# Order of work in the first expert layer of a small language-model tower: weight splits, routing and biases at its start, sums and projections at its end

**Profiler page.** The page is one execution under the profiler, slowest core; times in us unless marked ns, Lnnn a source line. Parts: engine busy times, 40 slices in busy tenths (PEclk is TensorE's granted clock), DMA queues, the critical chain, the costliest instruction groups (busy, mean ns, idle before and its releaser), DMA issues.

```text
span 657.8 us, 12627 instructions
## 1 busy us (share of the span) xinstructions
PE 568.1 (86%) x4907; PEld 468.8 (71%) x4907; DVE 392.3 (60%) x1112; ACT 320.5 (49%) x618; POOL 227.6 (35%) x302
## 2 busy tenths in 40 slices
PE   3367899999999999889791689999866999999996
PEld 2355687888887887679671568888664889788885
DVE  2446677777777767602844246776578734555664
ACT  2144645444545544424341437767303543777773
POOL 9970122121112111131105337466511200346652
PEclk9869999999999999999986779999986999999999
DMA  5225455544455545000000053223000000433221
GB/s 170 71 62 137 98 128 131 133 107 97 102 121 134 129 107 136 28 3 1 1 8 0 1 153 108 69 85 120 17 1 0 1 1 1 129 101 93 93 68 32
DMA packets 29359, 48.97 MB, mean 74 GB/s; under 512 B 5201, under 2 KB 18457, under 8 KB 29250
## 3 DMA queue, kind: packets, MB, share of 16 engines
q1 hardware_dynamic: 29300, 48.17, 28.4%
HBM read 21.87 MB, written 1.12 MB: 35 GB/s over the span
## 4 chain that ended last, share of the span: by engine, by line
PE 57%; POOL 16%; issue 11%; DVE 9%; ACT 5%; DMA 2%; POOLq 0%; SPq 0%; DVEq 0%; ACTq 0%
PE bank L1329 11%; PE bank L1288 7%; PE bank L1233 6%; PE bank L1234 6%; PE bank L1235 6%; PE bank L1314 5%; PE bank L1315 5%; PE bank L1584 4%; POOL arena L669 4%; POOL arena_r L572 4%; ACT arena_r L824 2%; POOL arena_r L657 2%; ACT bank L820 1%; DVE ln L893 1%; POOL w_hi L644 1%
## 5 line engine op out<-in xcount | busy, mean ns | idle before, releaser
L1042 DVE TENSOR_TENSOR arena_r<-bank,arena_r 128x512 fp32r<-128x512 f32 (+2 forms) x160 | 93.3, 585 | 85.2 <-ACT arena_r L824 84.0
L933 DVE CUSTOM_DVE_ANT_0 arena<-bank,arena 128x128 f32<-128x128 f32 (+3 forms) x128 | 62.9, 491 | 33.3 <-PE bank L1288 20.0
L1288 PE MATMUL bank<-arena_r 128*128 128x512 f32 (+1 forms) x192 | 76.6, 400 | 2.4 <-DVE max_part L935 1.3
L776 ACT ACTIVATE arena<-bank 128x512 f32<-128x512 f32 (+3 forms) x120 | 54.9, 469 | 44.9 <-PE bank L1315 43.1
L820 ACT ACTIVATE bank<-bank,b 128x512 f32<-128x512 f32 (+2 forms) x96 | 48.6, 525 | 52.3 <-PE bank L1235 52.2
L1233 PE MATMUL bank<-arena_r,qk_lo 128*128 128x512 f32 (+2 forms) x160 | 58.1, 363 | 17.1 <-issue 16.8
L1314 PE MATMUL bank<-arena_r 128*128 128x512 f32 x192 | 69.4, 362 | 2.5 <-ACT arena L776 1.6
L824 ACT CAST arena_r<-bank 128x512 fp32r<-128x512 f32 (+1 forms) x128 | 68.3, 533 | 4.1
L1315 PE MATMUL bank<-arena_r 128*128 128x512 f32 x192 | 66.6, 347 | 0.0
L626 POOL TENSOR_SCALAR_AFFINE_SELECT arena<-arena 128x128 f32<-128x128 f32 x88 | 25.7, 292 | 109.3 <-ACT arena L776 106.1
L1235 PE MATMUL bank<-arena_r,qk_lo 128*128 128x512 f32 (+2 forms) x160 | 57.4, 359 | 0.0
(11 more groups left out here) (208 smaller groups left out, 1299.7 us busy)
## 6 DMA issues: line engine op xcount, KB each, us to landing
arena_r<-arena SPq DMA_DIRECT2D x80, 256.0 KB, 4.5
arena<-gates_f SPq DMA_DIRECT2D x8, 576.0 KB, 4.1
arena_r<-qk_lo SPq DMA_DIRECT2D x16, 256.0 KB, 5.2
w<-in_w_f SPq DMA_DIRECT2D x16, 256.0 KB, 4.2
w<-in_w_g SPq DMA_DIRECT2D x16, 256.0 KB, 4.7
arena<-gates_g SPq DMA_DIRECT2D x8, 512.0 KB, 4.2
inverse<-in_inverse SPq DMA_DIRECT2D x1, 896.0 KB
fwd_pair<-in_fwd_pair SPq DMA_DIRECT2D x1, 768.0 KB
```

The lines of the kernel that those rows point to most:

```text
L933: dve.tensor_tensor_reduce(masked_rows[:, 0:width], sm[m % 2][:, 0:width], mask_w[:, HALF - width:], 1.0, -3.0e38, ALU.add, ALU.max, to).t ...
L1042: dve.tensor_tensor(hid_lo[layer][:, c, first:first + n], values, high, ALU.subtract).then_inc(hid_lo_ready[layer], 1)
L1288: pe.matmul(sm[m % 2][:, 0:cols], query_hh[b][:, P * j:P * (j + 1)], key_hl[b][:, HALF * c:HALF * c + cols], start=True, stop=True).then_i ...
```

**Old kernel.**

| | us |
|---|---|
| median of 3 runs | 659.42 (659.31 to 661.09) |
| the profiled execution | 659.47 |
| its span, first to last instruction | 657.8 |
| busy in it: PE, DVE, ACT, POOL | 568.1, 392.3, 320.5, 227.6 |

**Computes.**

```python
xf = jnp.fft.rfft(x, axis=1, norm='ortho')
h = jnp.concatenate([xf.real, xf.imag], axis=-1) @ pin_w + pin_b
logits = h @ router_w + router_b
topk_logits, topk_idx = jax.lax.top_k(logits, TOP_K)
topk_w = jax.nn.softmax(topk_logits, axis=-1)
hid = gelu(einsum('bfd,edh->befh', h, w1) + b1[None, :, None, :])
all_out = einsum('befh,ehd->befd', hid, w2) + b2[None, :, None, :]
moe_out = jnp.sum(take_along_axis(all_out.swapaxes(1, 2), topk_idx) * topk_w, axis=2)
of = moe_out @ pout_w + pout_b
ot = jnp.fft.irfft(complex(of[:, :, :D], of[:, :, D:]), n=S, axis=1, norm='ortho')
ot = layernorm(ot) * ln_g + ln_b
return ot + residual
```

**Modification.** The banks in PSUM of the turned weights and of the biases are others, so that the biases use two banks in turn. On POOL the w2 splits of experts 0 and 1 stand ahead of the residual base and the power; at the last expert the three sums stand ahead of the splits for the second layer. On SP expert 2's weights are loaded ahead of the store of the gates, and the store of the second layer's gates stands behind expert 4's. On DVE the logits stand ahead of expert 0's low halves, and the routing ahead of parts 2 and on. On PE the weights are turned right after expert 0's first down product, the biases of the first two parts stand behind the next up product, and at the end the two projections stand in a row, each with its rows in the order of `OUT_ROWS`, ahead of both transforms back. DVE's bias adds of both batches stand together ahead of the unfolding. ACT's list follows. No arithmetic is added or left out.

```diff
-TURN_BANK = (4, 5, 0)
-BIAS_BANK = 5
+TURN_BANK = (3, 4, 5)
+BIAS_BANK = (5, 4, 5)
+ORDER = ((0, 1, 2), (0, 1))
 LAST_ORDER = ((0, 2, 1), (0, 1))
+OUT_ROWS = (4, 5, 6, 7, 1, 2, 3, 0)
...
             sp.dma_start(gate_w, a["gate_w"]).then_inc(gate_inputs, 16)
+            load_weights(2)
             sp.wait_ge(wsel_t_ready, 3)
             sp.dma_start(gates_dram[0][:], wsel_t).then_inc(gates_stored[0], 16)
             load_gate(0, 0)
             load_gate(0, 1)
-            load_weights(2)
-            sp.wait_ge(wsel_ready, 2)
-            sp.dma_start(gates_dram[1][:], wsel_g).then_inc(gates_stored[1], 16)
             for e in range(2, E):
                 load_weights(e + 1)
                 load_gate(0, e)
+                if e == 4:
+                    sp.wait_ge(wsel_ready, 2)
+                    sp.dma_start(gates_dram[1][:], wsel_g).then_inc(gates_stored[1], 16)
...
             def split_and_add(layer, e):
                 K, n = NPARTS[layer], layer * E + e
+                last = layer == 0 and e == E - 1
+                if last:
+                    for k in range(K):
+                        add_out(layer, e * K + k)
                 if n + 2 < 2 * E:
                     pool.wait_ge(hidden_done[layer], (e + 1) * GROUPS[layer])
                     split_w1(n + 2, e % 2)
-                add_out(layer, e * K)
+                if not last:
+                    add_out(layer, e * K)
                 if n + 1 < 2 * E and n:
                     split_w2(n + 1)
-                for k in range(1, K):
-                    add_out(layer, e * K + k)
+                if not last:
+                    for k in range(1, K):
+                        add_out(layer, e * K + k)
...
-            pool.wait_ge(gap_ready, 1)
-            pool.tensor_tensor(odds[:], euler[:], gap[:], ALU.pow).then_inc(odds_ready, 1)
+            for n in range(2):
+                split_w2(n)
             pool.wait_ge(ln_ready, 2 * NT)
             pool.wait_ge(fourier_loaded, FOURIER_LOADS * 16)
             pool.tensor_tensor(base[:], h[:], ln[:], ALU.add).then_inc(base_f_ready, 1)
             pool.wait_ge(base_f_ready, 1)
             pool.tensor_tensor(base[:], base[:], ln_b[:].unsqueeze(1).broadcast_to([P, NT, D]), ALU.add).then_inc(base_f_ready, 1)
-            for n in range(2):
-                split_w2(n)
+            pool.wait_ge(gap_ready, 1)
+            pool.tensor_tensor(odds[:], euler[:], gap[:], ALU.pow).then_inc(odds_ready, 1)
...
+            def place_biases(i):
+                first, n = BIASES[i]
+                act.wait_ge(biases_done, i + 1)
+                act.copy(acc_f[:, first:first + n], bank[BIAS_BANK[i]][:, 0:n]).then_inc(acc_biased, 1)
+            hidden(0, 1, 0)
+            place_biases(0)
+            place_biases(1)
+            hidden(0, 1, 1)
+            place_biases(2)
             hidden(0, 1, 2)
...
-            for k in (1, 2):
-                hidden_low(0, 0, k)
...
             dve.tensor_tensor(gap[:], top8[:, :, 1:2], top8[:, :, 0:1], ALU.subtract).then_inc(gap_ready, 1)
+            hidden_low(0, 0, 1)
             for t in range(FT):
                 dve.max_index(idx8[:, t, :], top8[:, t, :], logits[:, t, :]).then_inc(idx_ready, 1)
-            hidden_low(0, 1, 0)
...
             weights_of(choice[:], share[:], FT, wsel_f, route, 4, wsel_ready)
+            hidden_low(0, 0, 2)
+            hidden_low(0, 1, 0)
+            hidden_low(0, 1, 1)
+            scale_out(0, 0)
+            scale_out(0, 1)
+            hidden_low(0, 1, 2)
+            scale_out(0, 2)
...
-            biased(0)
+            for b in range(B):
+                biased(b)
...
                 unfold(b)
-                if b == 0:
-                    biased(1)
...
             down(0, 0, 0)
+            turn_weights()
             up_part(0, 1, 0)
+            pe.wait_ge(wsel_t_ready, 3)
+            expert_biases(0)
+            expert_biases(1)
             down(0, 0, 1)
+            expert_biases(2)
             up_part(0, 1, 1)
-            turn_weights()
-            pe.wait_ge(wsel_t_ready, 1)
+            pe.wait_ge(acc_biased, 2)
             down(0, 0, 2)
-            expert_biases(0)
             up_part(0, 1, 2)
-            expert_biases(1)
-            expert_biases(2)
             pe.wait_ge(acc_biased, 3)
             expert_steps(0, 1)
...
-            pe.wait_ge(acc_added[0], E * NPARTS[0] - 1)
+            pe.wait_ge(acc_added[0], slot_of(0, E - 1, 0) + 1)
             project_out(0)
-            transform_back(0)
             pe.wait_ge(acc_added[0], E * NPARTS[0])
             project_out(1)
+            transform_back(0)
             transform_back(1)
```

More of the change, by code:

```diff
@@ L389, in tower, with part_order @@
         gates_dram = [nc.dram_tensor("gates_f", [E, FT * P], F32), nc.dram_tensor("gates_g", [E * TB, P], F32)]
+        def part_order(layer, e):
+            return LAST_ORDER[layer] if e == E - 1 else ORDER[layer]
         def slots(layer):
-            return [(e, k) for e in range(E) for k in (LAST_ORDER[layer] if e == E - 1 else range(NPARTS[layer]))]
+            return [(e, k) for e in range(E) for k in part_order(layer, e)]
         def slot_of(layer, e, k):
@@ L830, in _ @@
             hidden(0, 0, 2)
-            hidden(0, 1, 0)
-            hidden(0, 1, 1)
             for i in range(3):
@@ L836, in _ @@
                 act.copy(wsel_t[:, 4 * i * P:4 * i * P + n], bank[TURN_BANK[i]][0:E, 0:n]).then_inc(wsel_t_ready, 1)
+            def place_biases(i):
[7 more added lines that the diff above has]
+            place_biases(2)
             hidden(0, 1, 2)
-            for i, (first, n) in enumerate(BIASES):
-                act.wait_ge(biases_done, i + 1)
-                act.copy(acc_f[:, first:first + n], bank[BIAS_BANK][:, 0:n]).then_inc(acc_biased, 1)
             for e in range(2, E):
@@ L851, in _ @@
             act.wait_ge(pad_cleared, 3)
+            act.wait_ge(gates_stored[1], 16)
             for b in range(B):
@@ L1120, in _ @@
             dve.tensor_tensor(wsel_g, gate_no[:, 0, :], gate_no[:, 1, :], ALU.add).then_inc(wsel_ready, 1)
-            hidden_low(0, 1, 2)
-            for n in range(3):
-                scale_out(0, n)
             low_steps(0, 1)
@@ L1129, in biased @@
                 dve.wait_ge(of_done, 2 * b + 1)
+                dve.tensor_tensor(of[:, b, 4:8], got[1], pout_b[:, 1:2, :].broadcast_to([P, 4, D]), ALU.add).then_inc(of_ready, 1)
+                dve.wait_ge(of_done, 2 * b + 2)
                 dve.tensor_tensor(of[:, b, 0], got[0][:, 0, :], pout_b[:, 0, :], ALU.add).then_inc(of_ready, 1)
                 dve.tensor_tensor(of[:, b, 1:4], got[0][:, 1:4], pout_b[:, 1:2, :].broadcast_to([P, 3, D]), ALU.add).then_inc(of_ready, 1)
-                dve.wait_ge(of_done, 2 * b + 2)
-                dve.tensor_tensor(of[:, b, 4:8], got[1], pout_b[:, 1:2, :].broadcast_to([P, 4, D]), ALU.add).then_inc(of_ready, 1)
             def gather(b):
@@ L1447, in up_part @@
                         pe.wait_ge(hid_lo_ready[layer], piece(layer, e, k, c) - FC + 1)
-                    if (layer, e, k, c) == (0, 1, 2, 0):
-                        pe.wait_ge(wsel_t_ready, 3)
                     product3(up_bank(layer, e, k, c)[:, 0:n], (w1_hi[e % 2][:, w], w1_lo[e % 2][:, w]), (x_hi[:, x], x_lo[:, x])).then_inc(hidden_done[layer], 1)
@@ L1470, in expert_steps @@
                 for e in range(begin, E):
-                    for k in (LAST_ORDER[layer] if e == E - 1 else range(NPARTS[layer])):
+                    for i, k in enumerate(part_order(layer, e)):
                         down(layer, e, k)
-                        up_part(layer, e + 1, k)
+                        up_part(layer, e + 1, i)
             def route(tiles):
@@ L1502, in turn_weights @@
                 for t in range(FT):
-                    if t == 8:
-                        pe.wait_ge(hid_lo_ready[0], piece(0, 1, 1, 0) + 1)
                     mm = pe.transpose(bank[TURN_BANK[t // 4]][0:E, P * (t % 4):P * (t % 4 + 1)], wsel_f[:, t, :], ident[:])
@@ L1511, in expert_biases @@
                 first, n = BIASES[i]
[L1512 to L1516, removed]
+                if i == 2:
+                    pe.wait_ge(acc_biased, 1)
+                pe.matmul(bank[BIAS_BANK[i]][:, 0:n], b2[:], wsel_t[:, first:first + n], start=True, stop=True).then_inc(biases_done, 1)
             pe.wait_ge(logits_ready, 1)
             down(0, 0, 0)
+            turn_weights()
             up_part(0, 1, 0)
+            pe.wait_ge(wsel_t_ready, 3)
+            expert_biases(0)
+            expert_biases(1)
             down(0, 0, 1)
+            expert_biases(2)
             up_part(0, 1, 1)
-            turn_weights()
-            pe.wait_ge(wsel_t_ready, 1)
+            pe.wait_ge(acc_biased, 2)
             down(0, 0, 2)
-            expert_biases(0)
             up_part(0, 1, 2)
-            expert_biases(1)
-            expert_biases(2)
             pe.wait_ge(acc_biased, 3)
@@ L1533, in project_out @@
```

(6 more changed lines are left out.)

1 line of the change is left out of this document (removed).

**Estimate beforehand.** Bound by TensorE's chain, with a 14.36 us wait caused by GpSimd's order. From 659.47, minus 25.5 (front) and 3.8 (end), plus 10.3 (SBUF turns), came 640.5 us; range 637.5 to 643.5, chance 0.65.

**After the run.** New time over old: 0.973, so faster.

| | us, median (lowest to highest), runs | span of the profiled execution | mean clock |
|---|---|---|---|
| before | 659.54 (659.31 to 661.09), 4 | 657.8 | 0.941 |
| after | 642.09 (641.01 to 642.51), 4 | 640.8 | 0.951 |

The ratio is 0.973, with a 95% interval from 0.971 to 0.975: the change saves 17.4 us. 640.5 was forecast. Behind that small difference stand a loss of about 12 us which the change inflicts on itself, and gains that would be worth 29 without it.

A forecast was written before the change was run, and what follows sets the result against it.

The forecast's parts named there:

- the front: Start of expert layer one, up to expert 2's first gelu: forecast at 367.9 instead of 393.43, 25.5 us gained.
- The gap of 14 us: TensorE's 14.36 us wait before expert 0's first down product, for GpSimd's late w2 split; forecast to disappear.
- three bias copies of ACT: Copies added between the first gelus of experts 1 and 2; forecast 0 to 1.4 us, taken as 0.8.
- Turns on SBUF: GpSimd's splits and base adds alternating by whole instructions with VectorE's norm and fold; 10.3 us lost, bounds 0.2 to 9.6 + 2.5.
- the term for the clock: Slower TensorE clock after idling over 5 us ahead of the input transform; 0.7 us added to the 9.6 delay.
- Rival 1: VectorE keeps its turn through norm and fold until it pauses; collision costs only 0.6, total 630.8 us; chance 0.2.
- The split of w1 in the routing chain: GpSimd's split of expert 2's w1 delays VectorE's routing before the weights by 0 to 2.3 us, taken as 1.7.
- The end: Layer's end: no idle before projections, full clock 2.4, batch 1's bias adds off the path 1.3; 3.8 us gained in all.
- rival 2: Clock stays low at the layer's end, which loses 1.5 instead of gaining 3.8; total 645.8 us; chance 0.1.
- rival 3: TensorE's clock falls in the expert loop, up to 12.7 us per period; 679 us with three such periods; chance 0.03.
- rival 4: The power, behind splits and base adds on GpSimd, comes late and TensorE waits at the transposes; 659 us; chance 0.02.

The follow-up runs named there:

- all behind the fold: The changed kernel with GpSimd's two early w2 splits and two residual base adds waiting until VectorE has ended the fold; 630.23 us, ratio 0.956 to the kernel before.
- kernel with early splits: The changed kernel with only the two base adds waiting for the fold, the w2 splits left beside the norm; 637.11 us, ratio 0.965 to the kernel before.

**Why the prediction came out as it did.**

Forecast 640.5, measured 642.09. The mechanisms that carry the sum (the order on POOL, the turns on SBUF, the projections in a row at full clock) were the ones named. One step failed (2) and one term was too small (3). That the front came out so near is luck in part, as two errors in it cancel (1).

1. **The gap of 14 us**: gone. What the front would give without the collision was forecast as 25.5, and with the end 29.3; with all behind the fold the kernel is 29.5 below before. Within it two errors cancel. Counted from the norm's power, expert 1's first gelu came 1.2 earlier than forecast (31.26 in that kernel, 354.4 - 321.95 = 32.45 forecast), as the weights were turned 29.3 after that power and not 30.35, and the way from there to expert 2 was 1.0 longer.
2. **The step that failed there** is "three bias copies of ACT", taken at 0.8, with the bias products counted as hidden "beside ACT's gelus". From expert 1 to expert 2 it took 14.49, not 13.5. PE is busy for 14.43 of it, against 11.87 of a later period of 12.71. The 2.56 between them are its own bias products (2.0 us, and 0.4 for the small one) and little else, and the period has only some 0.8 to cover them. The doubled products bear this out: with them no run was below 643.53, where the changed kernel took 642.51 at most.
3. **Turns on SBUF, 10.3 forecast**: 11.9 measured. The size on DVE was near: the norm's end 7.7 after its power (7.85 forecast), the fold's end 20.35 (20.55), the transform's start 20.5 (20.65). Too small was the term for the clock, 0.7: the transform took 6.2 at a clock of 0.52, and 3.28 where the fold is free. That is 2.9, of which under 1 is regained behind it. The rule of the Trainium skill, "SBUF — State Buffer", section "Who interferes with whom", with which 640.5 went, agrees with this trace: the fold's two-input add was held for the 4.54 of a base add. The same section adds that a VectorE instruction with at most one SBUF input, outside the 2-port modes, does not contend; the low part, with one input from PSUM and one from SBUF (0.69 beside a split), and the choice (0.17 amid a base add) agree. The norm and the odds, with one SBUF tensor each, were held; in which mode any of them ran no run shows.
4. **Rival 1** (DVE keeps its turn, 630.8) is out: it gives the time of a kernel that it doesn't describe, the one with the wait for the fold.
5. **The split of w1 in the routing chain, 1.7**: choice to weights took 2.9 in the changed kernel and 1.66 before, so 1.25; holding the split back gave 1.6.
6. **The end, 3.8**: 4.06 by the traces, 3.5 by undoing it. The copy came 2.8 earlier (2.4 forecast) and the bias adds of batch 1 gave 1.3. The clock was 1.00 in both projections, so rival 2 is out; the period stayed 12.71, so rival 3 is out too; POOL idled 16.8 ahead of the power and PE only 0.74 ahead of the transposes, so rival 4 is out.

What the runs add to the prediction: POOL's place alone is worth about 18 on the kernel before, if it is behind the fold. The order of DVE and PE adds about 7.7 (641.4 to 633.7, the latter 630.2 + 3.5, if the end is worth as much there), and the end 3.5. Of these 29 us the change spends 11.9 again, by moving POOL's work some 6 us too early.

**What to carry to other kernels.**

Idle time of an engine is free only if what it shares is idle too: before GpSimd gets work for an idle stretch, look at which VectorE instructions on the path run in that stretch, and whether they read SBUF alone, as the norm (one tensor) and the fold (two) do here. Beside VectorE's reads of PSUM, a few microseconds later, the same work cost little (630.2 in all, against 642.1), and the splits were as cheap still earlier, at the end of the attention (628.4 against 628.6). And count every engine's share of a moved step: the bias copies were costed, the products that feed them were not.

**What the runs showed of the hardware that was not expected.**

- The turns are lopsided, which the forecast had taken from rows of much shorter instructions. The four splits took 1.04 and 1.26 beside the norm, as they do alone, and the base adds 4.54 and 4.84 instead of 4.5, while the norm went from 2.41 to 6.05 and the fold's adds from 0.67 to 4.6 and 5.0. POOL's list had its next instruction ready each time, and the eight norm instructions passed beside two fills, two memsets and four splits: about one in each hand-over.
- A short instruction is held like a long one: a share of nine columns took 4.28 beside a base add, the fold's add of 512 columns 4.6.
- Not every POOL instruction holds DVE. In the changed kernel the power of the layer's closing norm (L605, 128x8) runs for 1.68 from 473.99; the eight DVE instructions beside it, each with two tensors from SBUF (L1185, from 473.82), take 2.18 together, and so do the next eight (L1190, from 475.92), which begin when POOL is done.
- The granted clock also reads 0.50 to 0.57 in stretches with PE busy throughout (5.7 us behind the doubled bias products, 4.0 us in the kernel with early splits), and by an estimate from these rows such a stretch costs 1.5 to 3 us: 15.95 - 14.48 = 1.5 in the second, and half of the 5.7 in the first. It was not tried to bring one about at will.
